# A shared expert beside sorted tiles: two of its four token groups are moved from behind the tile loop to ahead of it

## The diff under test

All four token groups of the shared expert run ahead of the loop on TensorE, ScalarE and VectorE, and none behind it; TensorE waits for the additions of all four groups instead of two before it transposes its first tile. No other instruction changes.

```diff
-        self.shared_steps((0, 1), shared_up, shared_down)
+        self.shared_steps(range(NG), shared_up, shared_down)
         pe.wait_ge(self.owners.sem, self.owners.at(1))
-        pe.wait_ge(self.s_added.sem, self.s_added.at(2 * 2))
+        pe.wait_ge(self.s_added.sem, self.s_added.at(2 * NG))
...
         pe.wait_ge(self.o_set.sem, self.o_set.at(self.tiles))
-        self.shared_steps((2, 3), shared_up, shared_down)
...
-        for n in range(2 * m):
+        for n in range(NG * m):
             shared_silu(n)
         silu(0, 0, 0)
         self.every_tile(act, step)
         out(self.tiles // RING - 1, RING - 1, self.tiles - 1)
-        for n in range(2 * m, 4 * m):
-            shared_silu(n)
...
-        shared_group(0)
-        shared_group(1)
+        for g in range(NG):
+            shared_group(g)
         dve.wait_ge(self.h_clear.sem, self.h_clear.at(RING))
...
         self.every_tile(dve, step)
-        shared_group(2)
-        shared_group(3)
         dve.wait_ge(self.s_added.sem, self.s_added.at(2 * NG))
```

## The computation

```python
E, K, H = (8, 2, 176)          # experts, chosen per token, hidden
HS = 2 * 176                   # hidden of the shared expert
logits = x @ gate_w
scores = softmax(logits, axis=-1)
topk_w, topk_idx = top_k(scores, K)
...
g = silu(einsum('td,edh->teh', x, w_gate)) * einsum('td,edh->teh', x, w_up)
routed = einsum('teh,ehd,te->td', g, w_down, comb)
shared = silu(x @ sw_gate) * (x @ sw_up) @ sw_down
out = routed + shared
```

## The kernel as it stood

| | |
|---|---|
| median of three runs | 2333.4 us |
| profiled execution, its own time | 2340.76 us |
| its span | 2338.7 us |
| TensorE busy | 1877.6 us (80%) |
| VectorE busy | 1145.7 us (49%) |
| ScalarE busy | 744.6 us (32%) |
| GpSimd busy | 495.3 us (21%) |
| mean granted TensorE clock | 0.884 |
| chain that ended last | PE 62%, DVE 16%, issue 7%, another core or an unknown queue 5% |

### Its profile

How to read it: one execution, slowest core, us unless ns; L and a number is a source line. 1 busy time by engine, 2 the same in 40 slices (tenths; PEclk the granted TensorE clock), 3 DMA queues, 4 the chain that set the end, 5 groups by cost and what they waited for, 6 DMA issues and landing times.

```text
span 2338.7 us, 35125 instructions
## 1 busy us (share of the span) xinstructions
PE 1877.6 (80%) x10328; PEld 1034.2 (44%) x10329; DVE 1145.7 (49%) x2341; ACT 744.6 (32%) x1396; POOL 495.3 (21%) x840
## 2 busy tenths in 40 slices
PE   6689888899849998673999687689566999876992
PEld 3333433343235665461666446366342333344761
DVE  7677667777142221762222247233277777461423
ACT  1266666666501121111111110122023666610220
POOL 2222222122130000543000220500442211124022
PEclk9599999999669999775999888889877999987996
DMA  3331111112220001101000220222223111002322
GB/s 94 77 112 36 36 36 27 29 36 91 94 86 23 22 22 46 55 1 42 20 25 25 67 100 2 72 81 92 76 61 76 36 27 26 1 9 82 100 90 77
DMA packets 97303, 123.48 MB, mean 53 GB/s; under 512 B 19704, under 2 KB 77976, under 8 KB 96408
## 3 DMA queue, kind: packets, MB, share of 16 engines
q1 hardware_dynamic: 87960, 96.67, 14.4%
q0 software_dynamic: 9216, 25.18, 3.3%
HBM read 78.35 MB, written 42.86 MB: 52 GB/s over the span
## 4 chain that ended last, share of the span: by engine, by line
PE 62%; DVE 16%; issue 7%; another core or an unknown queue 5%; ACT 4%; POOL 3%; DMA 2%; SPq 1%; DVEq 0%; ACTq 0%; POOLq 0%
PE psum L1258 11%; PE psum L905 8%; DVE region_a L695 6%; PE psum L888 6%; PE psum L1279 6%; PE psum L842 5%; PE psum L1493 4%; ACT region_w L779 2%; PE psum L314 2%; PE psum L1465 2%; PE psum L1511 2%; PE psum L1512 1%; PE psum L1696 1%; PE psum L1268 1%
## 5 line engine op out<-in xcount | busy, mean ns | idle before, releaser
L779 ACT ACTIVATE region_w<-psum 128x512 f32<-128x512 f32 x864 | 491.8, 598 | 321.5 <-PE psum L888 317.4
L695 DVE TENSOR_REDUCE region_a<-psum 128x1 f32<-128x640 f32 (+7 forms) x576 | 522.8, 952 | 134.5 <-PE psum L847 86.9
L1258 PE MATMUL psum<-region_w,region_a 128*128 x608 | 271.7, 600 | 1.4 <-DVE region_a L1334 1.2
L842 PE MATMUL psum<-region_a,y_norm 48*128 48x512 bf16 (+7 forms) x816 | 225.4, 350 | 49.4 <-DVE region_a L695 33.1
L888 PE MATMUL psum<-y_norm,region_a 51*128 51x512 bf16 (+1 forms) x612 | 232.0, 411 | 33.2 <-ACT region_w L779 20.4
L905 PE MATMUL psum<-region_w,region_a 128*32 128x512 f32 (+3 forms) x2304 | 249.9, 524 | 0.3 <-POOL region_w L598 0.3
L598 POOL TENSOR_SCALAR_AFFINE_SELECT region_w<-region_w 128x512 f32<-128x512 f32 x192 | 122.4, 637 | 589.7 <-ACT region_w L779 585.8
L1153 POOL DMA_INDIRECT y_norm<-result_rows,region_a x64 | 63.2, 987 | 716.9 <-DMA result_rows<-region_a 578.6
L1258 PEld LDWEIGHTS psum<-region_w,region_a 128*128 128x128 f32 x608 | 114.1, 193 | 132.4 <-issue 132.4
L1465 PE MATMUL psum<-y_t,region_w 128*128 128x512 f32 (+1 forms) x192 | 100.9, 680 | 76.2 <-DVE ctx L1584 66.1
L1341 DVE TENSOR_TENSOR region_a<-psum,region_a 128x512 f32<-128x512 f32 x76 | 52.7, 693 | 215.5 <-PE psum L1258 215.5
(11 more groups left out here) (186 smaller groups left out, 2561.3 us busy)
## 6 DMA issues: line engine op xcount, KB each, us to landing
region_a<-sorted_rows SPq DMA_DIRECT2D x116, 128.0 KB, 2.0
result_rows<-region_a SPq DMA_DIRECT2D x116, 128.0 KB, 1.7
y_norm<-a_q SPq DMA_DIRECT2D x132, 64.0 KB
sorted_rows<-ctx SPq DMA_DIRECT2D x1, 4992.0 KB, 17.0
y_norm<-b_q SPq DMA_DIRECT2D x36, 128.0 KB
region_w<-in_f_wg SPq DMA_DIRECT2D x1, 4096.0 KB, 13.6
region_w<-in_f_wu SPq DMA_DIRECT2D x1, 4096.0 KB, 12.2
region_w<-in_f_wd SPq DMA_DIRECT2D x1, 4096.0 KB, 15.1
```

The source lines that it names most:

```text
L695: dve.tensor_reduce(dst, src, AX_X, ALU.max, negate=True).then_inc(self.max_done.sem, 1)
L779: act.activation(self.p[col % P_RING][:, :, i % 4, :], c.bank[ST_BANK + s % 2].rearrange("p (h t) -> p h t", h=GQ), ACT.Exp, scale=self.sc ...
L842: mm = pe.matmul(bank[:, 0:n], q, kp[lo_row:hi_row, lo:lo + n], start=True, stop=not diag, skip_group_check=True)
L1258: mm = pe.matmul(bank[:, :], self.yt[:, f, :], w[:, f, bass.ds(own * self.hidden + 512 * half, 512)], start=(f == 0), stop=(f == FT - 1))
```

## Timing with the edit

Run time went up by 0.67%.

The changed kernel takes 2353.85 us (median of ten runs, 2347.26 to 2361.7) against 2339.27 us (ten runs, 2329.94 to 2342.55) before: ratio 1.0067, 95% interval 1.0048 to 1.0085, slower by 14.6 us. Its profiled execution took 2347.86 us.

A forecast was written before the change was run, and what follows sets the result against it. A chain (scatter, shared steps, loop, shared steps, gathers), not any engine's busy share, sets the end in both layers; +54 us ahead of the loops less 40 behind gives +14 us, 2347 us, range 2330 to 2361.

The forecast's parts named there:

- Two terms of the sum: Both layers: six steps added ahead of each loop, 54 us for two; time coming back behind the loops, about 40 us.
- no room ahead of the loop: Eighth layer: sorted rows start loading at 2141.24, the second shared group ends at 2150.9; six more steps land behind this.
- The six steps ahead of the loop: Each layer's front: six steps of 5.16 us, 31 us, less about one projection (3.60 us) in the scatter wait: 27 us.
- What comes back behind the loops: Ahead of the attention layer and at the program's end: 29 to 47 us come back, about 40 taken.
- two cases: Behind the loops: rows taken as they land, about 22 and 25 us; held until gathers end, about 14 and 14.7 us.
- A loop that starts on TensorE at its full clock: Loop start: with VectorE following the gathers without a stop, gives back 50 us or more of the 54.
- the strongest way to the other side: VectorE follows the gathers without a stop and the loop starts at full clock: 2335 us, no change; same had chance 0.40.

## Afterwards

### Why the prediction was right in its sum, and where its terms missed

The forecast was 2347 us, slower by 14 us, range 2330 to 2361; measured were 2353.85 us against 2339.27, slower by 14.6 us. The main cause stands as it was argued: ahead of the loop the moved work is fully exposed, behind it a part had run beside the gathers. With the two moved token groups left out altogether the kernel took 2293.67 us, so they cost 46 us behind the loop and 60 us ahead of it. The part that was hidden shows in the traces: with the gathers made to wait, the six steps behind a loop took 36.5 us by themselves, but leaving them out shortened the stretch behind the loop by only 23 us in the sixth layer and 26 us in the eighth. Two terms of the sum were too small, by about 12 and 11 us, and they cancelled; that the size came out so close is in part luck.

- **That there is no room ahead of the loop held.** The scatter was over before the shared steps were done, and TensorE starts the loop behind the last addition. From the first silu that ScalarE could run after its long wait during the scatter (1523.70 before, 1518.41 after) to the loop's first transposition it was 6.6 us before (1530.3) and 40.2 us after (1558.6), 33.6 us more in the sixth layer. The whole of it lies behind the wait.
- **The six steps ahead of the loop were sized 27 us a layer and cost 33.7 and 32.0 us.** I multiplied the 5.16 us of a step inside a group. At each change of group VectorE holds the next product back behind an addition that waits for the last down step, so TensorE stops for 2 us, and in some cases its next projection took 5.37 us at a mean granted clock of 0.68 in place of 3.60 us. With the additions put behind the first two products of the next group, and all groups still ahead of the loop, the kernel took 2338.67 us, 15.2 us less and level with the kernel before (ratio 0.9996, 0.9975 to 1.0017); in its trace the stretches in front were 27.7 and 28.0 us longer than before the change. So the measured loss is about as large as what the new order gave back. Whether the move by itself then costs nothing is not shown: the kernel before has such changes of group too, and it was not run with the new order.
- **What comes back behind the loops was taken as 40 us, out of 29 to 47, and was 23.7 + 27.7 = 51.4 us.** I took a value between two cases: that VectorE takes up the gathered rows as they land, or that it is held until the gathers are over, as an addition behind the eighth loop had stood 35.8 us for a cause that the trace cannot name. The better one came: VectorE added the gathered rows while later gathers were still being issued, and the unnamed wait did not return behind the loops. At the end, where 25 us had been forecast for this case, 27.7 us came back; all but the last group of rows were added before the last gather.
- **A loop that starts on TensorE at its full clock**, named as part of the strongest way to the other side, came: the first transpositions took 0.63 us in place of 1.09, and the loops were 2.3 and 2.1 us shorter, at a mean granted clock of 1.00 and 0.98 against 0.97 and 0.97. The size is not clear of the noise: with the two groups left out and nothing added ahead of the loop, the eighth layer's loop took 106.2 us, 1.7 us less than before.
- **The sum.** Fronts +65.7, behind -51.4, loops -4.4: +9.9 us in the traces against +14 forecast; the spans differ by 7.0 and the medians by 14.6. Single executions of either kernel spread over 12 to 15 us, so the traces and the medians do not contradict each other, but the last 5 us are not placed in any stage.

What stretched the groups behind the loop before the change was left open in the forecast and is partly settled. With the gathers made to wait until the shared groups were added, and all else as before the change, the six steps took 36.5 us behind either loop instead of 50.8 and 62.4, with no unnamed wait. So it was the gathers running beside them that held them, not their place in the program; but with steps and gathers one after the other the whole was slower still, 2364.59 us in the one run taken. Work that is held for 25 to 36 us beside another transfer can still be cheaper there than in a place where nothing runs beside it.

### What to carry to other kernels

Before work is moved across a loop, ask on each side what would end last without it: here the gathers (40 us of issue at the end of the program) hid part of two groups, while ahead of the loop the first two groups already outlasted the scatter. Take the cost of a pipelined stage from a stretch that holds its boundaries, not from the beat inside a group: the stops at the boundaries cost 4 to 6 us a layer in the traces, and the kernel without them was 15.2 us faster, the difference between slower and no change. And where an in-order engine finishes one group and starts the next, let it issue the next group's first products ahead of the addition that waits.

### What the runs showed of the hardware

While GpSimd's indirect DMAs ran (one about every 1.26 us, 0.96 + 0.30), other engines took up TensorE's results late: in the kernel before, VectorE stood for 17.9 to 35.8 us ahead of an addition in four places, two ahead of the loops and two behind, and began it 7 to 25 us after the down steps that it waited for were recorded as done. Behind the eighth loop, the last down step of group 2 is recorded from 2280.02 for 1.89 us, and VectorE's addition starts at 2306.99; the gathers were issued until 2301.6:

```profile
2280.02 1.89 PE L1478 MATMUL psum<-region_w,ctx 96*128 96x256 f32 x8
```

The durations of single matmuls did not change (1.89 us a down step, with gathers and without). With the gathers made to wait until the shared groups were added, the waits behind the loops vanished, and those during the scatters stayed. Why the results are taken up late was not tried and stays open.

That the engines waited for their code is unlikely. The Trainium skill, "Runtime: NRT & Kernel Launch", section "Instruction fetch mechanics", says that an engine's instructions are refilled in blocks of 16 KiB of 256 instructions while the current one runs, and that the cost is mostly hidden. The page of the changed kernel agrees in the size, 1.20 MB in 73 packets on its queue 8 (16.4 KB each), though not on its second instruction queue, 14, with 0.44 MB in 55 packets (8 KB each). And with the gathers made to wait, the same code at the same place behind the loop ran without the unnamed wait. The two queues on that page:

```profile
q8 instruction: 73, 1.20, 0.2%
q14 instruction: 55, 0.44, 0.1%
```
